# The low part of the value weight made by a negation and an adding DMA, its high part by a casting DMA

## What was changed

`v_raw` goes. The high part is loaded straight into `v_hi` by a DMA whose destination is float32r and that therefore casts; these DMAs are issued by GpSimd, six after its constants and two after the token products. `v_hi` and `v_lo` change places in memory, so that `v_hi` takes the place of `v_raw` and `v_lo` the one that is shared with the front. GpSimd writes `v_lo = -v_hi` chunk by chunk, and after every four chunks issues a DMA that reads the same 1 MB of the weight again and adds it to `v_lo`. ScalarE and VectorE have no part of it any more. A product waits for the adding DMA of its load (the semaphore `ld_v` at 32) and no longer for a chunk's subtraction.

```diff
--- before.py
+++ after.py
@@ -57,7 +57,6 @@
 ZR = 4
 VLOADS = 8
 XLOADS = (slice(0, 1), slice(1, 2), slice(2, 4), slice(4, 6), slice(6, 8))
-FIRST = 16
 WARMERS = 3
 WARM = (0, 0, 0, 2, 0, 0)
 CPL = CHUNKS // VLOADS
@@ -166,16 +165,12 @@
 
 
 
-        loaded = ExitStack()
-        v_raw = sb("v_raw", [P, P, P], at=loaded)
-        loaded.close()
-
         first = ExitStack()
         sb("before_first", [P, P * P // VLOADS * (VLOADS - 2)], at=first)
         win = sb("win", [P, B, T], at=first)
         wqkt = sb("wqkt", [P, 2 * PAIRS, P], at=first)
         first.close()
-        v_lo = sb("v_lo", [P, P, P], F32R)
+        v_hi = sb("v_hi", [P, P, P], F32R)
         front = ExitStack()
         ht = sb("ht", [P, B, TP], at=front)
         d = sb("d", [P, B * TILES, P], at=front)
@@ -197,7 +192,7 @@
         e2 = sb("e2", [P, TWOS, HEADS, M], at=front)
         assert FREE_2 + B * PM <= P * P
         front.close()
-        v_hi = sb("v_hi", [P, P, P], F32R)
+        v_lo = sb("v_lo", [P, P, P], F32R)
 
         def half(k):
             return slice(64 * (k % 2), 64 * (k % 2) + 64)
@@ -224,7 +219,7 @@
         ut_mm ut_evac uw_mm uw_evac gw_mm gw_evac out1_mm h1 
         f_stat f_root f_rec u_done u_mm ut_copy xhi_done xlo_done u2_step dist_mm d2_done d_root f_step f_pool
         f_max f_exp
-        ld_v0 ld_v1 ld_v2 ld_v3 ld_v4 ld_v5 ld_v6 ld_v7 vhi_a vhi_v vlo
+        ld_v0 ld_v1 ld_v2 ld_v3 ld_v4 ld_v5 ld_v6 ld_v7 v_neg
         yf_mm acc_step z_act accp o_sum_done ot_mm ot_evac o_mm fin stored""".split()}
 
 
@@ -252,10 +247,7 @@
             return bank[(CHUNKS * (i - 1) + c) % YBANKS if i else c % YFIRST]
 
 
-        def by_dve(c):
-            return c % 4 == 3 and c > 7 or c >= 28
-
-        def high_room(eng, c):
+        def low_room(eng, c):
 
             eng.wait_ge(s[f"ld_v{c // CPL}"], 16)
             eng.wait_ge(s["h_sum"], 1)
@@ -280,12 +272,6 @@
             sp.dma_start(pack_c[:], pack_c_in).then_inc(s["ld_c"], 16)
             sp.dma_start(pack_d[:], pack_d_in).then_inc(s["ld_d"], 16)
             sp.dma_start(rows[:], rows_in.partition_broadcast(P)).then_inc(s["ld_rows"], 16)
-            n = P // VLOADS
-            for k in range(VLOADS):
-                if k == VLOADS - 2:
-                    sp.wait_ge(s["tok_mm"], B)
-                    sp.wait_ge(s["g_mm"], 4)
-                sp.dma_start(v_raw[:, cols(k, n), :], vw[:, cols(k, n), :]).then_inc(s[f"ld_v{k}"], 16)
             for i in range(TILES):
                 sp.wait_ge(s["fin"], i + 1)
                 first = max(i * TILE, LEAD)
@@ -658,7 +644,7 @@
                 pe.wait_ge(s["xlo_done"], i + 1)
                 for c in range(first, last):
                     if i == 0:
-                        pe.wait_ge(s["vlo"], c + 1)
+                        pe.wait_ge(s[f"ld_v{c // CPL}"], 32)
                     if i == 0 and c == 0:
                         pe.wait_ge(s["h1"], TILES)
                     if i == 0 and c == 2:
@@ -808,15 +794,7 @@
                                          bias=msim[:, at:at + 1], accum_out=sums[:, at:at + 1])
                 ins.then_inc(s["e2_v"], 1)
 
-            def high_part(first, last):
-                for c in range(first, last):
-                    if not by_dve(c):
-                        high_room(act, c)
-                        act.activation(v_hi[:, cols(c, GRP), :], v_raw[:, cols(c, GRP), :], ACT.Copy)\
-                            .then_inc(s["vhi_a"], 1)
-
             convolved(0, 7)
-            high_part(0, 3)
             act.wait_ge(s["b_mm"], 1)
             act.activation(b_own[:], bank[0][:].rearrange("p (h m) -> p h m", m=M), ACT.Copy).then_inc(s["b_evac"], 1)
             keep_landmark_keys(0, 0)
@@ -863,14 +841,12 @@
             exponentials3(0)
             squared(0)
             exponentials3(1)
-            high_part(3, 10)
             convolved(1, 3)
             convolved(2, 5)
 
             act.wait_ge(s["poly_step"], 2)
             act.wait_ge(s["x_done"], 1)
             act.activation(pY[0][:], x[:], ACT.Copy, scale=cmx[:, 3:4]).then_inc(s["y0_done"], 1)
-            high_part(10, 12)
 
             def stepped(k):
                 act.wait_ge(s["y_mm"], k + 1)
@@ -882,17 +858,14 @@
                     act.activation(pZ[:], by_block(bank[1][:, 0:PM]), ACT.Copy).then_inc(s["z2_evac"], 1)
                     stepped(k - 1)
                     exponentials1(2)
-                    high_part(19, 21)
                 squared(k)
                 if k != RESYNC:
                     stepped(k - 1)
                 if k == 1:
                     exponentials3(2)
                     convolved(3, 6)
-                    high_part(12, 14)
                     exponentials3(3)
                 if k == 2:
-                    high_part(14, 19)
                     exponentials1(0)
                 if k == 3:
                     e3_kept(0)
@@ -906,11 +879,9 @@
                         ins = act.activation(ut[half(q)], bank[6][half(q), :].rearrange("p (a c) -> p a c", c=P)[:, :, cols(q, M)],
                                              ACT.Copy)
                     ins.then_inc(s["ut_evac"], 1)
-                    high_part(21, 25)
                 if k == 5:
                     a1_kept(0)
                     a1_kept(1)
-                    high_part(25, 28)
             stepped(ITERS - 1)
             a1_kept(2)
             act.wait_ge(s["gw_mm"], 1)
@@ -999,6 +970,13 @@
             pool.memset(inv2[:], 0.0).then_inc(s["zero_inv"], 1)
             pool.wait_ge(s["ld_a"], 16)
             pool.wait_ge(s["ld_b"], 16)
+
+            def high_load(k):
+                n = P // VLOADS
+                pool.dma_start(v_hi[:, cols(k, n), :], vw[:, cols(k, n), :]).then_inc(s[f"ld_v{k}"], 16)
+
+            for k in range(VLOADS - 2):
+                high_load(k)
             pool.tensor_scalar(beta_row[:], count, beta, None, ALU.mult).then_inc(s["betas"], 1)
             pool.wait_ge(s["betas"], 1)
             for k, value in enumerate((-15 / 4, 13 / 4)):
@@ -1006,11 +984,20 @@
                     ins = pool.tensor_scalar(eyes[r, k, :], ident[r, r], value, None, ALU.mult)
             ins.then_inc(s["eyes_set"], 1)
 
-            def low_part(c):
-                eng = "vhi_v" if by_dve(c) else "vhi_a"
-                pool.wait_ge(s[eng], sum(by_dve(k) == by_dve(c) for k in range(c + 1)))
-                pool.tensor_tensor(v_lo[:, cols(c, GRP), :], v_raw[:, cols(c, GRP), :],
-                                   v_hi[:, cols(c, GRP), :].bitcast(F32), ALU.subtract).then_inc(s["vlo"], 1)
+            def negated(c):
+                low_room(pool, c)
+                pool.tensor_scalar(v_lo[:, cols(c, GRP), :], v_hi[:, cols(c, GRP), :].bitcast(F32), -1.0, None, ALU.mult)\
+                    .then_inc(s["v_neg"], 1)
+
+            def low_added(k):
+                n = P // VLOADS
+                pool.wait_ge(s["v_neg"], CPL * (k + 1))
+                pool.dma_start(v_lo[:, cols(k, n), :], vw[:, cols(k, n), :], accum_op=ALU.add).then_inc(s[f"ld_v{k}"], 16)
+
+            pool.wait_ge(s["tok_mm"], B)
+            pool.wait_ge(s["g_mm"], 4)
+            for k in range(VLOADS - 2, VLOADS):
+                high_load(k)
 
             pool.wait_ge(s["eyes_set"], 1)
             pool.wait_ge(s["ld_rows"], 16)
@@ -1021,17 +1008,15 @@
             pool.wait_ge(s["a_evac_a"], 2)
             pool.wait_ge(s["a_evac_v"], 2)
             pool.tensor_copy(a_own[:], big_a[:, 0].rearrange("p h m -> p (h m)")).then_inc(s["a_kept"], 1)
-            for c in range(FIRST):
-                low_part(c)
+            for c in range(CHUNKS):
+                negated(c)
+                if c % CPL == 0 and c:
+                    low_added(c // CPL - 1)
+            low_added(VLOADS - 1)
             for i in range(TILES):
-                for c in range(FIRST + 2 * i, FIRST + 2 * i + 2):
-                    low_part(c)
                 pool.wait_ge(s["e1_sum"], 2 * i + 2)
                 pool.tensor_tensor(e1[R, i], e1[R, i], s1[R, i, :, None].to_broadcast([TILE, HEADS, M]), ALU.mult)\
                     .then_inc(s["a1_norm"], 1)
-            for c in range(FIRST + 2 * TILES, CHUNKS):
-                low_part(c)
-
 
             pool.wait_ge(s["u_done"], TILES)
             pool.tensor_tensor(h[R], h[R], out_b[R, None, :].to_broadcast([TILE, TILES, P]), ALU.add).then_inc(s["f_pool"], 1)
@@ -1158,11 +1143,6 @@
                 for k in range(2):
                     dve.reciprocal(inv2[half(k), cols(q, HEADS), k], sums[half(k), cols(q, HEADS)])\
                         .then_inc(s["inv_half"], 1)
-
-            def high_part(c):
-                assert by_dve(c)
-                high_room(dve, c)
-                dve.tensor_copy(v_hi[:, cols(c, GRP), :], v_raw[:, cols(c, GRP), :]).then_inc(s["vhi_v"], 1)
 
             keep_landmark_keys(0, 1)
             dve.wait_ge(s["own_mm"], 1)
@@ -1286,13 +1266,9 @@
                 if k == 2:
                     maxima1(0)
```

(7 more changed lines are left out.)

## What the kernel has to compute

```python
def _L0_ffn_ref(x, positions, scales, value_weight, out_W, out_b):
    diff = x[:, :, None, :] - positions[None, None, :, :]
    distances = jnp.linalg.norm(diff, axis=-1)
    interactions = scales / (distances + 0.1)
    attn = jax.nn.softmax(interactions, axis=-1)
    out = jnp.einsum('btn,btd,nde->bte', attn, x, value_weight)
    return out @ out_W.T + out_b
h = _L0_tok_ref(x, L0_tok_W, L0_tok_b)                      # x is (8, 375, 23), h is (8, 371, 128)
h = h + _L0_attn_ref(_layernorm(h), ...)
h = h + _L0_ffn_ref(_layernorm(h), ...)                     # value_weight is (128, 128, 128), float32
```

## The kernel as it stood

| | |
|---|---|
| time, median of 3 (lowest, highest) | 185.94 us (184.6, 186.82) |
| the profiled execution: its own time, its span | 184.08 us, 182.3 us |
| TensorE matmul, busy | 161.6 us (89%) |
| VectorE, busy | 142.7 us (78%) |
| ScalarE, busy | 116.3 us (64%) |
| GpSimd, busy | 106.1 us (58%) |
| chain that ended last | PE 50%, DVE 32%, issue 8%, ACT 4%, DMA 3% |
| `v_hi` copies on VectorE (L1165), share of that chain | 3% |
| eight loads of `v_raw`, 1,024 KB each, issue to landing | 21.2 us, median |
| rate of the DMA while they ran, 18 to 41 us | 325 to 360 GB/s |

### One profiled run, no edit

How to read it: one execution, slowest core, us unless ns; L and a number is a source line. 1 busy time by engine, 2 the same in 40 slices (tenths; PEclk the granted TensorE clock), 3 DMA queues, 4 the chain that set the end, 5 groups by cost and what they waited for, 6 DMA issues and landing times.

```text
span 182.3 us, 3762 instructions; the slowest of 8 cores (180.1 to 182.3 us)
## 1 busy us (share of the span) xinstructions
PE 161.6 (89%) x1279; PEld 124.3 (68%) x1279; DVE 142.7 (78%) x416; ACT 116.3 (64%) x349; POOL 106.1 (58%) x101
## 2 busy tenths in 40 slices
PE   7996999998972699589897499999999999999993
PEld 3457857953662576469787487888878788886883
DVE  0278953369999938987589859999899988999870
ACT  3369759637493058432872329999888788887830
POOL 4004002090079508967799820799969989399860
PEclk9999999999997569999999669999999999999999
DMA  6998999992000000000000000000000000000000
GB/s 122 239 339 162 340 343 325 358 360 101 4 0 0 4 0 4 2 0 5 0 5 0 0 0 4 0 0 2 0 4 0 2 0 14 2 0 4 0 14 13
DMA packets 3159, 12.62 MB, mean 69 GB/s; under 512 B 338, under 2 KB 1477, under 8 KB 1989
## 3 DMA queue, kind: packets, MB, share of 16 engines
q1 hardware_dynamic: 2997, 12.33, 21.7%
q10 hardware_dynamic: 144, 0.07, 0.2%
HBM read 12.20 MB, written 0.19 MB: 68 GB/s over the span
## 4 chain that ended last, share of the span: by engine, by line
PE 50%; DVE 32%; issue 8%; ACT 4%; DMA 3%; SPq 0%; DVEq 0%
PE bank L675 8%; PE bank L676 8%; PE bank L677 8%; DVE acc L1415 7%; PE bank L447 5%; DMA win<-win_in 3%; DVE v_hi L1165 3%; PE bank L401 3%; PE bank L310 2%; DVE big_a L1098 2%; PE bank L702 2%; PE bank L369 2%; PE bank L592 2%; DVE u_tok L1432 2%; DVE msim L1143 1%
## 5 line engine op out<-in xcount | busy, mean ns | idle before, releaser
L1054 POOL TENSOR_TENSOR acc<-acc,zring 126x512 f32<-126x512 f32 x41 | 52.6, 1293 | 17.3 <-ACT zring L971 15.3
L1012 POOL TENSOR_TENSOR v_lo<-v_raw,v_hi 128x512 fp32r<-128x512 f32 x32 | 42.7, 1364 | 18.6 <-ACT v_hi L815 11.6
L971 ACT ACTIVATE zring<-bank,fa 126x128 f32<-126x128 f32 x164 | 46.3, 397 | 8.7 <-PE bank L677 8.6
L1415 DVE SCALAR_TENSOR_TENSOR acc<-bank,fa,acc 126x128 f32<-126x128 f32 x172 | 46.3, 343 | 2.1 <-PE bank L677 1.9
L675 PE MATMUL bank<-v_hi,xhi 128*126 128x512 f32 x96 | 39.0, 406 | 0.0
L676 PE MATMUL bank<-v_lo,xhi 128*126 128x512 f32 x96 | 38.3, 399 | 0.0
L677 PE MATMUL bank<-v_hi,xlo 128*126 128x512 f32 x96 | 38.1, 397 | 0.0
L675 PEld LDWEIGHTS bank<-v_hi,xhi 128*126 128x126 f32 x96 | 18.4, 191 | 4.4 <-issue 0.4
L677 PEld LDWEIGHTS bank<-v_hi,xlo 128*126 128x126 f32 x96 | 18.2, 189 | 4.4
L676 PEld LDWEIGHTS bank<-v_lo,xhi 128*126 128x126 f32 x96 | 18.2, 190 | 3.8
L815 ACT ACTIVATE v_hi<-v_raw 128x512 fp32r<-128x512 f32 x23 | 12.8, 620 | 0.0
(11 more groups left out here) (215 smaller groups left out, 292.7 us busy)
## 6 DMA issues: line engine op xcount, KB each, us to landing
v_raw<-vw SPq DMA_DIRECT2D x8, 1024.0 KB, 21.2
pack_c<-pack_c_in SPq DMA_DIRECT2D x1, 1152.0 KB, 12.0
win<-win_in SPq DMA_DIRECT2D x3, 371.0 KB, 7.0
wqkt<-wqkt_in SPq DMA_DIRECT2D x1, 512.0 KB, 8.9
win<-win_in SPq DMA_DIRECT2D x2, 185.5 KB, 3.7
rows<-rows_in SPq DMA_DIRECT2D x1, 192.0 KB, 14.0
pack_b<-pack_b_in SPq DMA_DIRECT2D x1, 190.5 KB, 9.5
pack_d<-pack_d_in SPq DMA_DIRECT2D x1, 128.0 KB, 11.6
```

What stands on the lines that cost most here:

```text
L971: ins = act.activation(to, product_bank(i, c)[R, cols(j)], ACT.Copy, scale=fa[R, i, GRP * c + j:GRP * c + j + 1])
L1012: pool.tensor_tensor(v_lo[:, cols(c, GRP), :], v_raw[:, cols(c, GRP), :], v_hi[:, cols(c, GRP), :].bitcast(F32), ALU.subtract).then_inc(s[ ...
L1054: pool.tensor_tensor(to, to, zring[R, n % ZR, :], ALU.add).then_inc(s["accp"], 1)
L1415: ins = dve.scalar_tensor_tensor(to, prod, w, to, ALU.mult, ALU.add)
```

## Timing with the edit

New time over old: 1.0056, so slower.

The kernel after took 186.65 us in the median against 185.63 us for the kernel before, measured side by side: a ratio of 1.0056, 95% interval 1.0039 to 1.0074. The forecast was 178.6 us. It is slower by half a per cent.

What follows compares the result with a forecast made beforehand. From 60 to 105 us a serial chain (TensorE/VectorE iterations, then normalisation) was taken to bound the kernel; removing VectorE's copies saves 1.4 + 2.5 + 3.4 = 7.3 us, GpSimd's changes balancing: 178.6 us, range 173.5 to 186.0.

Steps and rivals of the forecast that it cites:

- The serial chain through VectorE's copies: 60 to 105 us: three places of the chain pass through VectorE's nine value-weight copies; removing them saves 7.3 us.
- The two in the iterations: Pseudo-inverse iterations: the copy ending at 73.2 costs the chain 1.4 us, the next 2.5 us (1.0 waiting, 1.5 copying).
- The one ahead of the first product: Five copies from 92.93 hold VectorE until 99.4; token sums start 2 us earlier, normalisation takes 0.35 not 1.11: 3.4 us.
- GpSimd's work beside VectorE, taken to balance: GpSimd's work lies beside previously undisturbed VectorE work until about 65 us, leaves alone what follows; net effect taken as zero.
- A negation at 0.6 to 1.2 us, and all of them done near 65 us: GpSimd: 32 negations replace subtractions of 1.36 us; with 16 DMA issues they run from 37 to about 65 us.
- The rival, slow adding DMAs: Adds at a quarter rate, 12 us each, end near 140, needed about 126: about 190 us; slower by over 1%: 0.13.

## Review

### Why the prediction was wrong

**The main cause.** The change made GpSimd's queue long enough to hold up a step behind it. Its 32 negations (1.49 us each) and eight issues of adding DMAs (about 0.87 us each) run back to back from 38.9 to 93.6 us, and the three normalisations of the attention weights, whose inputs were ready at 77.7, 82.3 and 83.1 us, were put behind all of them. TensorE stood still for 9.2 us until the first was done, and the stretch that contains this wait became 11.0 us longer. With the three steps put between the negations and nothing else changed, the kernel took 179.3 to 179.7 us, ratio 0.968 (0.954 to 0.982) to the kernel before; with the order left alone and twelve negations moved to ScalarE it took 178.3 us, and TensorE no longer waited; with the adding DMAs left out, 179.8 us, and the steps began 6.8 us earlier. The queue was shortened in two ways and reordered in one, and each brought back 6.8 us or more of the 186.65. Without the adding DMAs TensorE still waited 5.5 to 8.1 us, as it came to this point earlier too: this run shows that the end of the queue sets the time, the other two that the wait can be taken out.

**The serial chain through VectorE's copies: right in kind, its size borne out in part.** The prediction read three places of the chain in which copies of the weight on VectorE held it up, and summed them to 7.3 us. The two in the iterations were put at 3.9 us. Up to the reciprocal of the first row sums the slowest core gained 3.8 us, but the median of the eight cores only 2.0, so the near match is luck. The one ahead of the first product was put at 3.4 us; that stretch fell from 11.8 to 7.0 us on the profiled cores, 4.1 us in the median. Both gains are in the kernel after, 6.1 us by the medians, and are outweighed by the wait between them. They are not the copies' alone, as GpSimd's work beside VectorE changed as well: with the copies moved to ScalarE in the kernel before, and nothing else changed, the two stretches fell by 0.4 and 2.3 us and the kernel took about 4.8 us less.

**GpSimd's work beside VectorE, taken to balance: a term without a reason.** The prediction let the longer run of GpSimd's work beside VectorE and the quiet after it cancel. From the sums near 50 us to the first row sums' reciprocal the kernel before took 29.2 us and the kernel after 27.4 (medians of the eight cores). With the adding DMAs left out it was 20.1 us: the same 38 instructions of VectorE took 17.8 us in place of 25.0. So the adds cost this stretch about 7 us, and what went, subtractions and copies, had cost it about 9 (29.2 less 20.1), of which the prediction had priced the copies alone (3.9). For the measured time this term does not count, since TensorE then waited for GpSimd's queue in any case.

**A negation at 0.6 to 1.2 us, and all of them done near 65 us: the step that failed.** A negation takes 1.49 us on GpSimd, longer than the subtraction that it replaces (1.26 us at the least, 1.36 in the mean), so work that was meant to become lighter became heavier. The estimate leant on the wrong rows: a copy of the same size takes GpSimd 0.61 us in this trace, but `tensor_scalar` instructions of only 64x64 elements already took 0.4 to 0.8. The end at 65 us is that of the middle of the estimate (32 negations of 0.9 us from 37 us on end at 66), with nothing for the issues; at its upper end, 1.2 us, the negations alone end at 75. They ended at 93. The Trainium skill, GPSIMD Engine Reference, section "Elementwise — side-by-side cycle accounting", gives a best case of about 1.8 cycles per element, for a tight loop without branches, and 769 ns for 512 elements. The 1.49 us of this trace is nearly twice that, and the measurement decides.

**What stood behind in the queue: not looked at.** The prediction asked when the negations would be done for the products of the weight (first product at 105 us, comfortable) and did not ask who else waits for GpSimd. The diff shows it: the loop with the wait on `e1_sum` lost the subtractions that were spread around it, and all 32 negations moved ahead of it. With 54.7 us of work begun at 38.9 the queue reaches that loop at 93.6, and the row of the kernel before puts the need of it at 79.8. At 1.2 us for a negation and 0.87 for an issue it would have been reached near 84 us, shortly before TensorE ran out of other work at 85.8, and the wait would have been small: the two omissions, the cost and the waiter, made the loss together.

**The rival, slow adding DMAs: not what happened.** An adding DMA of 1 MB landed 9.3 to 10.2 us after its issue, at one issue every 6.5 us or so, and the last, issued at 93.0, was there long before the eighth load's first chunk was due. With part of the negations on ScalarE the adds were issued closer together, and the DMA moved 212 GB/s from 60 to 80 us, its share 1.02. That is 0.6 of the 340 GB/s of the plain loads before, and not a quarter of it. The kernel got slower by an engine's queue and not by the wait for a transfer.

**What the wait cost beyond itself.** TensorE's granted clock was 0.70 in the mean of 95 to 105 us in the kernel after, after its idle time of 9.2 us, that is, part of the stretch at the lower of its two levels (1.2 and not 2.4 GHz). The eight transposes that ended the wait took 2.09 us, and 1.08 with part of the negations on ScalarE, where there was no wait. In return the clock was 1.00 in 105 to 115 us, where the kernel before had 0.84, which may be part of why the product stage is 1 us shorter after; no run tests this.

**What stays open.** Whether the adds slow VectorE by their issues on GpSimd or by their transfers, and how the three places of the copies share the gain. The first product came at 99.85 us with only the order changed and at 96.95 us with twelve negations less on GpSimd; in the first of these GpSimd's queue still ended a wait (2.4 us on the slowest core), so the difference is not contention alone.

### What to carry to other kernels

When work moves to an engine with an in-order queue, add up the whole queue at measured durations and compare its time at each later instruction with the time at which that instruction's inputs are ready: the one that suffers need have nothing to do with the work that moved. DMA issues on GpSimd are entries of that sum (0.87 us each here). What the moved work does to the engines beside it is a second sum, and only a run that leaves it out shows it (here 7 us of VectorE's time for eight adding DMAs). Where the gain is real and only the queue is too long, one reordering, or a share of the work on an engine with idle time, gives it back.

### What was not expected of the hardware

On GpSimd, at 128x512 elements of float32, a `tensor_scalar` multiply into float32r took 1.48 us at least, a `tensor_tensor` subtraction 1.26 us, and a plain copy 0.61 us: two inputs were faster than one with a constant. The group of all negations in the run without adding DMAs:

```profile
L989 POOL TENSOR_SCALAR v_lo<-v_hi x32: 1478/1485/1779, 38.9 to 85.2; 128x512 fp32r<-128x512 f32 x32
```

The columns are the least, median and greatest duration in ns and the first and last start. ScalarE negated the same chunk in 0.62 us.

VectorE's instructions stretched to the length of GpSimd's subtractions beside them, and far less beside its negations. In the kernel before, with subtractions under way, a multiply of 128x256 took 1.37 us; the one before them took 0.28:

```profile
51.26 0.28 DVE L1212 TENSOR_SCALAR pSq<-pS 128x256 f32<-128x256 f32 x1
51.46 1.37 DVE L1213 TENSOR_SCALAR pY<-pS 128x256 f32<-128x256 f32 x1
```

The Trainium skill, SBUF — State Buffer, section "SBUF: two separate sides", says of the port pair that VectorE and GpSimd share that it is an exclusive lock, held for a whole instruction, and not a split of bandwidth. The trace of the kernel before agrees: 1.37 us is the duration of one subtraction (1.36 us in the mean), not a share of it. The run without adding DMAs does not: negations ran without a break from 38.9 to 86.8 us there, and two multiplications of the same shape beside them took 0.28 us each.

```profile
52.79 0.28 DVE L1191 TENSOR_SCALAR pSq<-pS 128x256 f32<-128x256 f32 x1
52.99 0.28 DVE L1192 TENSOR_SCALAR pY<-pS 128x256 f32<-128x256 f32 x1
```

No instruction of VectorE on 128x256 elements took more than 0.94 us between 50 us and the first reciprocal in that run, with negations of 1.49 us. Here the measurement decides.
